# Delta rule stage, gate and selective scan of a two-layer model: wider matmuls, statistics made earlier, row broadcasts made once

### Which function is being tuned?

```python
# layer 0: the delta rule in chunks of 32 tokens, 4 heads of 32
A = where(tri_lo_strict, kb @ k.T, 0)
inv = solve_triangular(eye + A, eye, lower=True, unit_diagonal=True)
u, w = inv @ v, inv @ kb
def step(S, xs):                                   # 16 chunks in a row
    u_i = ui - wi @ S
    o = qi @ S + where(tri_lo, qi @ ki.T, 0) @ u_i
    return S + ki.T @ u_i, o
# gate: four streams, 4 statistics (mean, variance, mean of |x|, norm) of each, per head
local_short, local_long = fir(v, 5 taps), fir(v, 64 taps)
stats = concat([_stats(local_short), _stats(local_long), _stats(delta_out), _stats(v)])
logits = gelu(concat([hs, stats]) @ mlp_w1 + mlp_b1) @ mlp_w2 + mlp_b2
probs = softmax(logits / temp) * (1 - 2 * 0.08) + floor
o = probs[0] * local_short + probs[1] * local_long + probs[2] * delta_out + probs[3] * v
# layer 1: two selective scans (forward, backward), 256 channels x 16 states
dA, dBu = exp(delta * A), delta * B * x
h = dA * h + dBu                                   # along 512 tokens
y = sum over states (h * C) + Dp * x
# beside it, a spectral branch: fft, 5-tap convolution over 512 x 512 channels, ifft, norm
```

### What was edited?

- Inverse: products on PE with the four heads of a chunk as one block diagonal 128x128 weight, where before there were 32x32 matmuls. ACT writes the blocks by head. The identity is added in PSUM by a matmul, where before DVE added it; ACT copies one of the two results of a level that DVE made before.
- 64-tap convolution: 10 groups stay on PE (3 of them before the delta stage), 14 taps go to DVE, 10 taps to ACT (products) and POOL (sums).
- Gate: absolute values and squares, their sums and the product of the hidden layer with the input are made for all streams but the delta output during the delta stage. The gate makes those of the delta output alone.
- Values come before queries and keys; the short convolution moves ahead. The later weight loads (5.3 MB) are issued only after the delta stage, and the convolution weights in two parts.
- Folding: 36 operations of 512 elements per partition instead of 8 of 2048 or 2560, placed in eight places of the gate and the feed-forward stage.
- Scan: the tiles are ordered so that 8 in a row share the B and C rows (4 before), with one PSUM bank for both and two accumulators to the end of the scan.

```diff
...
+def load_later(sp, m, d):
+
+    n = m.loads
     sp.dma_start(m.w[:, W_FIRST:], d["w"][:, W_FIRST:]).then_inc(n["w_rest"], 16)
     sp.dma_start(m.dft, d["time"].rearrange("p (a t n) -> p a t n", a=2, t=NT)).then_inc(n["dft"], 16)
     sp.dma_start(m.inv[:, :, :], d["inv"].rearrange("p (a n) -> p a n", a=4)).then_inc(n["inverse_dft"], 16)
...
-GROUPS_BETWEEN = {"z": (0, 1, 2), "y": (0, 1, 2), "xr": 2, "axr": 2, "wu": 3, "kwu": 3}
-assert sum(sum(x) if isinstance(x, tuple) else x for x in GROUPS_BETWEEN.values()) == FIR_GROUPS
+V_TAPS, G_TAPS = 14, 10
+FIR_GROUPS = (FIR_L - V_TAPS - G_TAPS) // SHIFTS
+
+V_SUM, G_SUM, FIR_PRODUCT = 34, 71, 35
+PRODUCTS = 4
+V_BETWEEN = {"inputs": 5, "level": (1, 1, 1), "xr": 4, "wu": 2}
+G_BETWEEN = {"gram": 2, "copied": (4, 2, 0), "xr": 0, "wu": 2}
+GROUPS_BETWEEN = {"inputs": 3, "xr": 2, "axr": 2, "wu": 3}
+together = lambda counts: sum(sum(x) if isinstance(x, tuple) else x for x in counts.values())
+assert (together(V_BETWEEN), together(G_BETWEEN), together(GROUPS_BETWEEN)) == (V_TAPS, G_TAPS, FIR_GROUPS)
...
+def near_taps(nc, v, m, k):
+
+    for j in range(m.v_taps, m.v_taps + k):
+        tap, acc = FIR_L - 1 - j, m.s(V_SUM)
+        w = m.W("fir_l")[:, tap:tap + 1]
+        if j == 0:
+            nc.vector.tensor_scalar(acc, tap_input(m, FIR_L, tap), w, None, ALU.mult).then_inc(m.marks["near_taps"], 1)
+        else:
+            v.wait_ge(m.marks["near_taps"], j)
+            nc.vector.scalar_tensor_tensor(acc, tap_input(m, FIR_L, tap), w, acc, ALU.mult, ALU.add).then_inc(m.marks["near_taps"], 1)
...
+def by_head_blocks(m, slot):
+
+
+    return m.work[:, slot:slot + 4, :].rearrange("p a n -> p (a n)").rearrange("p (c q t) -> p c q t", q=H, t=32)
...
+def stream_stat(nc, m, what, s, first=0, end=L, start=False, stop=False):
+
+    bank, row, src = {"mean": (MEAN_PS, 0, streams_of(m)[s]), "sq": (SQ_PS, 32, m.s(STREAM_SQ[s])), "abs": (ABS_PS, 64, m.s(STREAM_ABS[s]))}[what]
+    return nc.tensor.matmul(m.ps[bank][row:row + 16, first:end], m.T("stat_sel")[:, 16 * s:16 * s + 16], src[:, first:end], start=start, stop=stop)
...
+def hidden(nc, m, h, first=0, end=L):
+
+    return nc.tensor.matmul(m.ps[HID_PS[h]][:, first:end], m.W("W1x"), m.h[:, first:end], start=(first == 0), stop=False)
...
+        load_taps(sp, m, d, FW_FIRST, TAPS)
+        sp.wait_ge(m.marks["delta"], 1)
+        load_later(sp, m, d)
...
+        near_taps(nc, v, m, V_BETWEEN["inputs"])
...
+        def identity(g):
+            nc.tensor.matmul(m.ps[Z_PS[g]][:, gcol(g)], eye, eye_st, start=True, stop=False)
+
+        def by_blocks(bank, blocks, rhs, g):
+            for n in chunks(g):
+                last = nc.tensor.matmul(halves(bank)[:, :, cols(n % GRP)], blocks[:, n, :, :], rhs[:, :, cols(n)], start=True, stop=True)
+            return last
...
+        for g in range(2):
+            identity(g)
...
             for g in range(2):
-                pe.wait_ge(S["xt"], 2 * i + g + 1)
-                if i:
-                    pe.wait_ge(S["x"], 2 * (i - 1) + g + 1)
-                stacked(Z_PS[g], NAT, m.s(XST), g).then_inc(S["z"], 1)
+                if i == 0:
+                    pe.wait_ge(S["x"], g + 1)
+                    pe.wait_ge(S["nat"], g + 1)
+                else:
+                    pe.wait_ge(S["x_copied"], 2 * (i - 1) + g + 1)
+                if i == 0:
+                    added(Z_PS[g], NAT, m.s(XST), g).then_inc(S["z"], 1)
+                    continue
+                if i == 1:
+                    pe.wait_ge(S["nat_by_head"], H)
+                for n in chunks(g):
+                    last = nc.tensor.matmul(m.ps[Z_PS[g]][:, cols(n)], nat_blocks[:, n, :, :], m.s(XST)[:, cols(n)], start=False, stop=(n == chunks(g)[-1]))
+                last.then_inc(S["z"], 1)
...
-            long_taps(GROUPS_BETWEEN["y"][i])
...
+                if i < len(LEVELS) - 1:
+                    identity(g)
...
-            paired(AXR_PS[g], NAT, XR, g).then_inc(S["axr"], 1)
+            by_blocks(AXR_PS[g], nat_blocks, XR, g).then_inc(S["axr"], 1)
...
+        pe.wait_ge(S["abs_sq"], 4)
+        for s, first in ((0, True), (3, False)):
+            for what in ("mean", "sq"):
+                stream_stat(nc, m, what, s, start=first)
...
-            paired(WU_PS[g], XTST, R, g).then_inc(S["wu"], 1)
+            if g == 0:
+                pe.wait_ge(S["xt_by_head"], H)
+            by_blocks(WU_PS[g], xt_blocks, R, g).then_inc(S["wu"], 1)
...
-            paired(KWU_PS[g], KT, WU, g).then_inc(S["kwu"], 1)
+            by_blocks(KWU_PS[g], kt_blocks, WU, g).then_inc(S["kwu"], 1)
...
-        last.then_inc(S["o"], 1)
+            if n == NCH - 1:
+                last.then_inc(S["o"], 1)
+            if n == GRP:
+                pe.wait_ge(S["au_sb"], 2)
+            if n <= 12:
+                hidden(nc, m, (n - 1) // 4, 128 * ((n - 1) % 4), 128 * ((n - 1) % 4) + 128)
+            if n in FL_STATS_AT:
+                pe.wait_ge(S["abs_sq"], 6)
+                part = FL_STATS_AT.index(n)
+                for what in ("mean", "sq", "abs"):
+                    stream_stat(nc, m, what, 1, 256 * part, 256 * part + 256)
...
-            nc.vector.tensor_scalar(m.s(NAT)[:, gc], halves(GRAM_PS[g])[:, 1, :], -1.0, None, ALU.mult).then_inc(S["nat"], 1)
-            v.wait_ge(S["nat"], g + 1)
-            link(nc.vector.transpose(m.s(ZST)[:, gc], m.s(NAT)[:, gc]))
-            link(nc.vector.tensor_tensor(ch(m.s(ZST)[:, gc]), ch(m.s(ZST)[:, gc]), gmask("level1"), ALU.mult))
-            link(nc.vector.tensor_tensor(ch(m.s(XST)[:, gc]), ch(m.s(ZST)[:, gc]), gmask("ident_st"), ALU.add))
-            nc.vector.transpose(m.s(XTST)[:, gc], m.s(XST)[:, gc]).then_inc(S["xt"], 1)
+            nc.vector.tensor_tensor(ch(m.s(WST)[:, gc]), ch(halves(GRAM_PS[g])[:, 1, :]), gmask("level1"), ALU.mult).then_inc(S["gram_read"], 1)
+            v.wait_ge(S["gram_read"], g + 1)
+            link(nc.vector.tensor_tensor(ch(m.s(XTST)[:, gc]), ch(m.s(WST)[:, gc]), gmask("ident_st"), ALU.add))
...
-                link(nc.vector.tensor_tensor(ch(m.s(WST)[:, gc]), ch(m.ps[Z_PS[g]][:, gc]), gmask(f"level{s}"), ALU.mult))
-                nc.vector.tensor_tensor(ch(m.s(ZST)[:, gc]), ch(m.s(WST)[:, gc]), gmask("ident_st"), ALU.add).then_inc(S["z_plus"], 1)
+                nc.vector.tensor_tensor(ch(m.s(ZST)[:, gc]), ch(m.ps[Z_PS[g]][:, gc]), gmask(f"level{s}"), ALU.mult).then_inc(S["z_plus"], 1)
...
-                if s < LEVELS[-1]:
-                    nc.vector.tensor_copy(m.s(XST)[:, gc], m.ps[Y_PS[g]][:, gc]).then_inc(S["x"], 1)
+                if i < len(LEVELS) - 1:
+                    v.wait_ge(S["x_copied"], 2 * i + g + 1)
                 nc.vector.transpose(m.s(XTST)[:, gc], m.ps[Y_PS[g]][:, gc]).then_inc(S["xt"], 1)
+            near_taps(nc, v, m, V_BETWEEN["level"][i])
...
+        near_taps(nc, v, m, V_BETWEEN["xr"])
...
+        near_taps(nc, v, m, V_BETWEEN["wu"])
+        v.wait_ge(m.marks["taps_done"], 1)
+        v.wait_ge(m.marks["near_taps"], V_TAPS)
+        nc.vector.tensor_tensor(m.s(V_SUM), m.s(V_SUM), m.ps[FIR_PS][:, :], ALU.add).then_inc(S["fir_read"], 1)
...
+        def tap_products(k):
+
+            for j in range(multiplied[0], multiplied[0] + k):
+                tap = FIR_L - V_TAPS - 1 - j
+                if j >= PRODUCTS:
+                    a.wait_ge(m.marks["tap_sums"], max(1, j - PRODUCTS))
+                nc.scalar.activation(m.s(G_SUM if j == 0 else FIR_PRODUCT + j % PRODUCTS), tap_input(m, FIR_L, tap), ACT.Copy, scale=m.W("fir_l")[:, tap:tap + 1]).then_inc(m.marks["tap_products"], 1)
...
+            nc.scalar.activation(m.s(NAT)[:, gcol(g)], halves(GRAM_PS[g])[:, 1, :], ACT.Copy, scale=-1.0).then_inc(S["nat_sb"], 1)
...
+        def in_blocks(blocks, slot, h, done):
+            q = slice(DK * h, DK * h + DK)
+            nc.scalar.activation(blocks[q, :, h, :], ch(m.s(slot))[q, :, :], ACT.Copy).then_inc(S[done], 1)
...
+                if i < len(LEVELS) - 1:
+                    a.wait_ge(S["y"], 2 * i + g + 1)
+                    nc.scalar.activation(m.s(XST)[:, gcol(g)], m.ps[Y_PS[g]][:, gcol(g)], ACT.Copy).then_inc(S["x_copied"], 1)
+            if i == 0:
+                tap_products(G_BETWEEN["gram"])
+                a.wait_ge(S["kt"], 1)
+                for h in range(H):
+                    in_blocks(kt_blocks, KT, h, "kt_by_head")
+            else:
+                s = (0, 3)[i - 1]
+                nc.scalar.activation(m.s(STREAM_ABS[s]), streams_of(m)[s], ACT.Abs).then_inc(S["abs_sq"], 1)
+                nc.scalar.activation(m.s(STREAM_SQ[s]), streams_of(m)[s], ACT.Square).then_inc(S["abs_sq"], 1)
...
+            nc.gpsimd.tensor_tensor(total, total, m.s(FIR_PRODUCT + j % PRODUCTS), ALU.add).then_inc(m.marks["tap_sums"], 1)
...
-        sel = m.T("stat_sel")
-        for s in range(4):
-            nc.tensor.matmul(m.ps[0][0:16, :], sel[:, 16 * s:16 * s + 16], streams[s], start=(s == 0), stop=(s == 3))
-        for s in range(4):
```

(128 more changed lines are left out.)

360 lines of the change are left out of this document (188 added, 172 removed).

### Where does the old version spend its time?

How to read it: one execution, slowest core, us unless ns; L and a number is a source line. 1 busy time by engine, 2 the same in 40 slices (tenths; PEclk the granted TensorE clock), 3 DMA queues, 4 the chain that set the end, 5 groups by cost and what they waited for, 6 DMA issues and landing times. The chain is left out here.

```text
span 475.8 us, 7428 instructions; the slowest of 8 cores (460.5 to 475.8 us)
## 1 busy us (share of the span) xinstructions
PE 370.6 (78%) x2924; PEld 202.8 (43%) x2924; DVE 279.2 (59%) x504; ACT 193.8 (41%) x338; POOL 127.1 (27%) x130
## 2 busy tenths in 40 slices
PE   3945479869865648889999899975746796999794
PEld 0414244532521215466765247510123464767472
DVE  2049331248752139868898966799632444876573
ACT  2141001212802336656456544585245454544341
POOL 0500000000000000889987955786400000000000
PEclk9997598958955588988888788886755578999898
DMA  7999300000000000287330600000000000000000
GB/s 211 349 331 311 76 4 4 4 3 3 1 0 0 0 1 0 68 242 177 90 88 1 160 18 0 1 1 1 0 0 0 2 0 1 1 0 0 9 4 11
DMA packets 6631, 25.85 MB, mean 54 GB/s; under 512 B 2106, under 2 KB 2362, under 8 KB 6084
## 3 DMA queue, kind: packets, MB, share of 16 engines
q1 hardware_dynamic: 6596, 25.38, 18.6%
HBM read 20.27 MB, written 1.84 MB: 46 GB/s over the span
## 5 line engine op out<-in xcount | busy, mean ns | idle before, releaser
L1574 DVE TENSOR_TENSOR_SCAN work<-ps,work 128x512 f32<-128x512 f32 x64 | 77.9, 1218 | 17.4 <-issue 14.9
L1629 POOL TENSOR_TENSOR work<-work 128x512 f32<-128x512 f32 x63 | 79.5, 1271 | 25.0 <-DVE work L1574 22.8
L1453 PE MATMUL ps<-work 128*128 128x263 f32 (+1 forms) x204 | 57.1, 443 | 0.0
L1543 ACT ACTIVATE ps<-work,decay_rates 128x512 f32<-128x512 f32 x64 | 44.0, 690 | 18.2 <-DVE work L1574 15.2
L1453 PEld LDWEIGHTS ps<-work 128*128 128x128 f32 x204 | 45.0, 222 | 13.2 <-issue 3.7
L634 PE MATMUL ps<-work 32*32 32x32 f32 (+1 forms) x1768 | 30.5, 222 | 21.0 <-issue 9.1
L1562 DVE TENSOR_TENSOR work<-work,ps 128x512 f32<-128x512 f32 x64 | 42.4, 664 | 3.6 <-PE ps L1399 3.6
L1794 PE MATMUL ps<-work,weights 128*128 128x256 f32 x160 | 41.5, 405 | 2.4 <-DVE work L1836 2.1
L634 PEld LDWEIGHTS ps<-work 32*32 32x32 f32 x1768 | 26.3, 121 | 33.5 <-issue 21.7
L1794 PEld LDWEIGHTS ps<-work,weights 128*128 128x128 f32 x160 | 31.2, 201 | 10.9 <-issue 4.8
L1230 POOL MEMSET work<- 128x8 f32 x1 | 0.1, 107 | 127.7 <-DVEq L250 127.7
(11 more groups left out here) (333 smaller groups left out, 596.5 us busy)
## 6 DMA issues: line engine op xcount, KB each, us to landing
work<-scan_rows SPq DMA_DIRECT2D x48, 128.0 KB, 3.3
work<-in_fw_dram SPq DMA_DIRECT2D x1, 5120.0 KB, 26.4
weights<-in_w_dram SPq DMA_DIRECT2D x1, 3263.5 KB, 36.7
work<-work SPq DMA_DIRECT2D x16, 128.0 KB, 2.3
scan_rows<-work SPq DMA_DIRECT2D x3, 512.0 KB, 4.1
work<-work SPq DMA_DIRECT2D x16, 71.5 KB, 18.6
work<-in_time_dram SPq DMA_DIRECT2D x1, 1036.0 KB, 39.3
dft_chan_inv<-in_inv_dram SPq DMA_DIRECT2D x1, 1024.0 KB, 42.9
```

The costliest lines, as they stand in the source:

```text
L1453: last = nc.tensor.matmul(bank(unit)[:, 0:width[kind]], ps[j][0], ps[j][1], start=(j == 0), stop=(j == len(ps) - 1))
L1543: nc.scalar.activation(da_of(i)[:, :], m.s(pair_of(i)[0]), ACT.Exp, scale=m.a_rep[:, c:c + 1]).then_inc(S["da"], 1)
L1574: nc.vector.tensor_tensor_scan(h_of(i)[:, s], da_of(i)[:, s], dbu_of(i)[:, s], 0.0, ALU.mult, ALU.add).then_inc(S["h"], 1)
L1629: nc.gpsimd.tensor_tensor(hc(i), h_of(i), m.s(C_CREP + i // GROUP % 2), ALU.mult).then_inc(S["hc"], 1)
```

### How fast was the old version?

| stretch, us | what | PE | PEld | DVE | ACT | POOL | clock | DMA share |
|---|---|---|---|---|---|---|---|---|
| 0 to 35.1 | loads, norm, projections | 20.00 | 7.47 | 9.08 | 11.54 | 6.83 | 1.00 | 0.94 |
| 35.1 to 105.3 | delta rule | 48.91 | 31.04 | 29.39 | 6.58 | 1.09 | 0.79 | 0.23 |
| 105.3 to 152.5 | gate | 35.96 | 13.00 | 29.33 | 17.83 | 0.00 | 0.72 | 0.00 |
| 152.5 to 170.3 | feed-forward | 11.11 | 3.53 | 3.45 | 5.72 | 0.00 | 0.66 | 0.00 |
| 170.3 to 200 | inputs of layer 1 | 23.98 | 13.18 | 20.22 | 16.42 | 9.58 | 0.89 | 0.05 |
| 200 to 344.5 | scan and spectral branch | 127.33 | 66.61 | 119.48 | 77.36 | 109.57 | 0.80 | 0.27 |
| 344.5 to 475.8 | routing and experts | 103.27 | 68.00 | 68.24 | 58.40 | 0.00 | 0.80 | 0.01 |

### What did the forecast say?

Layer 0 was taken as bound by a chain of short dependent steps, the scan by DVE with PE close behind; 476.65 - 14 (delta) - 14.7 (gate) - 2 (scan) + 1 (clock) was given as about 446 us, 80% range 432 to 459.

### Did it help?

New time over old: 0.965, so faster.

The changed kernel took 466.36 us (median of 5 runs, 457.98 to 483.46), the kernel before 476.65 us. That median takes in runs in which one die was slower than the other; the ratio, which leaves them out, is 0.965 with a 95% interval of 0.954 to 0.976, which is 16 or 17 us (0.035 of 476.65) and not the 30 us that were forecast.

A forecast was written before the change was run, and what follows sets the result against it.

The forecast's parts named there:

- Gate, forecast -14.7: Gate stage: statistics of one stream alone and folding in pieces together take 14.7 us off.
- 12.8 for the statistics: Gate: first statistics matmul to first use of finished statistics falls from 17.3 us to 4.5 us, 12.8 off.
- 1.9 for the folding at the softmax: Gate: folding held DVE until 131.66, logits were there at about 129.8; pieces should fit into waits, 1.9 us off.
- Delta stage, forecast -14: Delta stage of 70 us: work leaving DVE and PE and a vanishing PE gap take 14 us off.
- what left VectorE: Delta stage: the identity leaves DVE, 0.42 us per half of each level; one of two results per level goes to ACT.
- the tap groups: Delta stage: six of 16 tap groups leave PE, three more leave the stage, at 2.78 us for six groups.
- a gap of 4.2 us: Delta stage: 4.2 us in which PE had nothing to wait for during bulk loads should go, as loads are issued later.
- Scan, forecast -2: Scan: PE loses 7 us of row matmuls, 3 us off, against 1 us more at the end for the second accumulator.
- Clock, forecast +1: Delta and gate stages: with less work PE is more often at the lower clock, 1 us back.
- The way to a slower time: ACT and DVE late every level, PE at 1.2 GHz through both stages, scan starved: near 482 us; chance of slower 0.04.

### Why was the prediction half right?

The forecast was 446 us, in a range of 432 to 459 us; the kernel took 466.36 us.

**What decided the measured gain** is the gate: 46.9 us before, 33.2 after, -13.7. It took two parts of the change together. With the statistics ahead but the folding in large operations, the gate took 49.8 us; with the folding in small pieces but the statistics as before, 45.1 us. The three other streams' sums and the hidden layer's product were moved into the delta stage, which left 3.5 us between the first statistics matmul and the use of the finished statistics instead of 17.3; and VectorE, whose two small operations stand in that path, must then be free within 3 us of the stage's start, which it was when it worked in pieces of 0.69 us and not when it worked in pieces of 2.8.

**Gate, forecast -14.7, measured -13.7.** The size was right, and the account of it was not. It was given as two terms that add (12.8 for the statistics, 1.9 for the folding at the softmax). Measured, the whole change without the small pieces of folding is worth +2.9 in the gate, and the small pieces alone -1.8; only both together give -13.7. VectorE's folding at the start of the stage was hidden behind 12 us of statistics matmuls, and would have been uncovered by their removal.

**Delta stage, forecast -14, measured -0.5. This is the step that failed.** Its sum took off what left VectorE, the tap groups and a gap of 4.2 us, and put no price on the new form of the products nor on the sums and the hidden layer's product that moved in; and its clock term was one microsecond, for both stages together. It also read the time of tap groups wrongly: the row of 2.78 us holds 24 matmul records, and a group of four matmuls leaves 8, so this is three groups and not six. That error made the forecast gain too small and not too large, so it does not explain the miss.

- The block diagonal products. One matmul gives two records. In the levels 32 records with 128x128 weights and 32 columns took 6.9 us at 1.2 GHz and, in the run with taps put back between the levels, 3.76 us at 2.4 GHz, whereas the 128 records of 32x32 that they replace took 1.3 to 2.2 us. With 64 columns instead of 32, 32 records took 3.79 us at 2.4 GHz, as long as with 32, so it is not the columns streamed that such a product pays for. The count falls to a quarter and the length of one rises by more. With all of them undone, and their copies left out, the delta stage ended 4.9 us earlier. The Trainium skill, page "TensorE: Matmul & The Clock Gate", section "LDWEIGHTS (loading the stationary operand)", says that a weight load takes the number of columns divided by 1.2 in ns, whatever the rows. For 128 columns that is an estimate of 107 ns by that page; the traces come near it at 2.4 GHz, with 118 ns a record, and not at 1.2 GHz, with 215 ns.
- The clock. Before, TensorE had six tap groups, matmuls of 512 columns, between the levels, and rose to 2.4 GHz at 58 to 62 us on its eight cores. Without them it worked at 1.2 GHz until 67 to 73 us, though on the core looked at it was busy in all of 48 to 64 us. With four of the remaining groups put back between the levels, the same work in another order, the delta stage ended 6.4 us earlier on six of eight cores, and 3.7 us earlier in the mean of all. This overlaps with the 4.9 us above, as the higher clock also nearly halves the block products; no run has both. So taking matmuls out of the levels, which looked like pure saving, took away what raised the clock there.
- The gap of 4.2 us in which TensorE waited for nothing visible "should go, since those loads are issued later". It did not: a gap of 3.1 to 5.4 us, and a second of 1.8 to 2.4, stand in the first level on all eight cores. On core 1 of the changed kernel the loads were over by then; the timeline and the busy times of that core:

```profile
36.97 0.40 PE L747 MATMUL ps<-work 32*32 32x32 f32 x25
...
40.88 1.56 PE L747 MATMUL ps<-work 32*32 32x32 f32 x100 [3.52 <-issue]
```

```profile
38.50:40.80 2.30, 0.00 (x0) 0.00 (x0) 0.00 (x0) 2.22 (x4) 0.37 (x1) 0.66 0.03 7
```

The DMA share is 0.03, and the gap is 3.52 us. So the bulk loads do not have to be in flight for it. What ends it is the supply of instructions: all 242 gaps of this kind in the eight profiled kernels end 1.2 to 1.7 us after a packet of 16384 bytes has landed on the instruction queue (here at 39.45 us), and they follow each other after 127 or 128 matmul records or a multiple of that. They sum to 6.3 us a core before and 6.0 in the changed kernel, so 0.3 us was gained and not 4.2. With all block products made narrow again they sum to 14.1, which takes back 8 of the 15 us that were expected of that run. The Trainium skill, page "Runtime: NRT & Kernel Launch", section "Instruction fetch mechanics", says that fetching is hidden behind the issue of instructions; these gaps do not agree with it.

**Scan, forecast -2, measured +3.3, and +0.9 before it.** The row matmuls did become fewer, 20 records less in the stage (393 for 413) and up to 4.5 us less of busy TensorE on cores of like clock, but VectorE sets the scan, with 113 us of work in either version. The price was elsewhere and was not looked for: by the new order the first eight tiles need eight different pairs of copied rows, where four pairs served sixteen tiles. Only four pairs are there in time, the next come through memory, and ScalarE waited 5.7 to 9.9 us for them. In front of the first scan the C row and its copy now come before the B row. With the old scan put back the stage took 120.8 us again. How much of the 3.3 us is this wait and how much a lower clock is separated in part only. In the changed kernel a core with 5.7 us of the wait and a clock of 0.93 in the stage needed 121.1 us, the others, with 6.5 to 9.9 us, were at 0.88 to 0.90 and needed 123.7 to 126.1. Among all cores in the new order, six with 5.2 to 5.8 us of wait at 0.92 to 0.94 needed 120.6 to 121.2 us, so the first 5 to 6 us of it are nearly free; one with 5.0 us at 0.89 and one with 7.7 us at 0.92 both needed 123.6. In the old order, cores at the higher clock had 0.93 to 0.94 in the stage in every profiled kernel; why most have less in the new order is open.

**Clock, forecast +1.** That less work would leave TensorE at the lower clock was named, and its size was far off in the delta stage alone: putting tap matmuls back between the levels gave 6.4 us on six cores and 3.7 in the mean.

**The way to a slower time.** It named work moved to ScalarE and VectorE, a lower clock in both stages and a scan starved by the new order. The last two did happen, in part: the clock with the 3.7 to 6.4 us above, the scan and the step before it with 4.2. TensorE's busy time in the delta stage grew from 48.9 to 63.6 us on the slowest core, by a third, where this way had it grow by half.

**The sum.** 476.65 - 14 - 14.7 - 2 + 1 is 447 and not 446, which is small beside the miss. On cores of like clock 8.5 us were gained of the 30: the delta stage fell short by 13.5, the scan by 5.3, the gate by 1, and the feed-forward stage, the inputs of layer 1 and the last stage, for which nothing was put down, took 2.5 more; the 1 us put down for the clock comes off again. Of the 2.5, 0.9 is the C row in front of the first scan; the rest is not explained by a run.

### What carries over to other kernels?

Price a new form of matmul by a row that has its form, weight load included, before crediting it with the fewer instructions; a block diagonal weight paid the full width for every small product here. Count the instructions of long runs of small matmuls as well: they can wait for their own instructions, which shows as gaps at even distances in records. Work between short steps may be what keeps TensorE at its higher clock: before moving it away, look at the granted clock of that stretch, and afterwards again. When a stage gets shorter by moving one thing out, list what else was hidden behind it (here long operations of VectorE), and when tiles are reordered, count how many loaded operands the first tiles need.

### What did the runs show of the hardware?

- TensorE was granted 1.2 GHz through 16 us in which it was busy all the time with short products, most of its time in those of 32 columns (48 to 64 us); the granted clock rose only after matmuls of 512 columns had begun: begun at 66.54 us, 0.81 in 68 to 72 on one core of the changed kernel; begun at 48.43 us, 0.70 in 48 to 52 and 1.00 in 52 to 56 on a core of the run with taps between the levels. On two of that run's eight cores it fell back to 1.2 GHz, and the stage ended at 107.5 and 107.7 us.
- Gaps of TensorE of 0.8 to 5.4 us without any releaser, most of them inside runs of 32x32 matmuls, on all cores, the one looked at with a DMA share of 0.03. Of 242 such gaps each ended 1.2 to 1.7 us after a packet of 16384 bytes had landed on the instruction queue; within a stage they lay 127 or 128 matmul records apart, or a multiple of that.
- 32 records with 128x128 fp32 weights and 32 moving columns took 3.76 us at 2.4 GHz and 6.9 us at 1.2 GHz; with 64 columns 3.79 us at 2.4 GHz.
- The same program had cores at a mean clock of 0.80 to 0.81 and of 0.84 to 0.85 in one execution, and the scan alone took 132.2 to 133.4 us on the one kind and 120.8 us on the other.
